# The masked exponential of a graph attention layer: PSUM bank or SBUF buffers between ScalarE and VectorE

### Which function is being tuned?

```python
def _L1_gnn_ref(x, adj_a, adj_b, W_sa, a_sa, W_gcnb, b_gcnb, Wa, ba, Wb, bb):
    type_sum_a = adj_a @ x
    ...
    h = x @ W_sa
    s_left = h @ a_sa[0, :Hd]
    s_right = h @ a_sa[0, Hd:]
    scores = s_left[:, None] + s_right[None, :]
    e = jnp.where(adj_a != 0, jnp.exp(-jax.nn.leaky_relu(scores, 0.01)), 0.0)
    attn = e / (jnp.sum(e, axis=1, keepdims=True) + 1e-05)
    x_a = attn @ h
    x_b = adj_b @ (x @ W_gcnb) + b_gcnb
    return jax.nn.sigmoid(attn_a * x_a + attn_b * x_b)
...
deg = jnp.maximum((adj != 0).astype(jnp.float32).sum(-1), 1.0)
x = _layernorm(x + _L0_gnn_ref(x, adj, deg[..., None], L0_gnn_W, L0_gnn_b), axis=-1)
x = _layernorm(x + _L1_gnn_ref(x, adj, adj, ...), axis=-1)
```

### Which lines change?

The exponential is written into the `em` buffer of its step, and VectorE's minimum and mask read and write that buffer in place. The bank `e1x` is gone. The waits that guard the reuse of an `em` buffer (its reader `elo` and the row sum, four steps back) go from VectorE's mask to ScalarE's exponential, and the exponential no longer waits for the mask of the step before.

```diff
         accA, accE = bank[2:4], bank[0:2]
-        e1x = bank[6]
...
                 act.activation(af[:, k % AF_SLOTS, :], chunk, ACT.Copy, bias=-ZERO).then_inc(s_af, 1)
-                after(act, s_em, n)
+                after(act, s_elo, n - EM_SLOTS + 1)
+                after(act, s_rs, n - EM_SLOTS + 1)
                 if not isinstance(n, int):
                     past(act)
-                act.activation(e1x[:, :], sl, ACT.Exp, bias=nsr[:, T * PACK + b:T * PACK + b + 1],
+                act.activation(em[:, k % EM_SLOTS, :], sl, ACT.Exp, bias=nsr[:, T * PACK + b:T * PACK + b + 1],
                                scale=SLOPE - 1.0).then_inc(s_e1, 1)
...
                 dve.wait_ge(s_af, n + 1)
-                after(dve, s_elo, n - EM_SLOTS + 1)
-                after(dve, s_rs, n - EM_SLOTS + 1)
-                dve.scalar_tensor_tensor(out=em[:, k % EM_SLOTS, :], in0=e1x[:, :],
+                dve.scalar_tensor_tensor(out=em[:, k % EM_SLOTS, :], in0=em[:, k % EM_SLOTS, :],
                                          scalar=qsr[:, col:col + 1], in1=af[:, k % AF_SLOTS, :].bitcast(F32),
                                          op0=ALU.min, op1=ALU.mult).then_inc(s_em, 1)
```

### What does the profiler show before the change?

One profiled execution on the slowest core, in us unless ns is written; L12 is line 12 of the kernel. 1 busy time (PEld: TensorE's weight loads), 2 busy tenths in 40 slices (PEclk: granted clock), 3 DMA queues, 4 the chain that ended last, 5 costly groups with the idle time before them and its releaser, 6 DMA issues. The chain is left out here.

```text
span 1002.7 us, 18364 instructions
## 1 busy us (share of the span) xinstructions
PE 950.5 (95%) x4490; PEld 782.4 (78%) x4490; DVE 864.0 (86%) x1702; ACT 691.0 (69%) x1266; POOL 499.8 (50%) x547
## 2 busy tenths in 40 slices
PE   4889999999999989999999999999999999999993
PEld 3668888888888768888788788788878878878873
DVE  5488888888888978799799889979979989997986
ACT  6767666666663658776767777777777777777751
POOL 1233233223322657565656656656656665656661
PEclk9999999999999999999999999999999999999997
DMA  9999989888873344543344333333323334232421
GB/s 334 320 346 301 362 259 282 267 278 268 271 220 121 105 147 185 200 137 119 141 166 148 110 117 123 112 137 109 138 99 132 114 111 140 102 141 107 146 67 49
DMA packets 54042, 176.37 MB, mean 176 GB/s; under 512 B 6354, under 2 KB 20466, under 8 KB 45170
## 3 DMA queue, kind: packets, MB, share of 16 engines
q1 hardware_dynamic: 54002, 175.94, 52.2%
HBM read 159.12 MB, written 16.79 MB: 175 GB/s over the span
## 5 line engine op out<-in xcount | busy, mean ns | idle before, releaser
L519 POOL TENSOR_TENSOR acc<-acc,em 128x512 f32<-128x512 f32 x184 | 271.6, 1476 | 182.6 <-DVE w L956 82.4
L1103 PE MATMUL bank<-X,af 128*128 128x512 f32 x1024 | 261.0, 404 | 5.6 <-DVE X L744 4.8
L902 DVE TENSOR_TENSOR elo<-em,ehi 128x512 fp32r<-128x512 f32 x256 | 260.7, 1019 | 0.0
L893 DVE SCALAR_TENSOR_TENSOR em<-bank,qsr,af 128x512 f32<-128x512 f32 x256 | 190.6, 744 | 56.5 <-ACT bank L655 53.6
L1103 PEld LDWEIGHTS bank<-X,af 128*128 128x128 f32 x1024 | 187.9, 191 | 43.4 <-issue 5.6
L655 ACT ACTIVATE bank<-slB,nsr 128x512 f32 (+1 forms) x256 | 175.1, 684 | 53.8 <-DVE em L893 51.6
L651 ACT ACTIVATE af<-adjw 128x512 fp32r (+1 forms) x256 | 161.0, 629 | 65.6 <-PE bank L1194 61.5
L1193 PE MATMUL bank<-af,xs 128*128 128x512 f32 x512 | 202.2, 395 | 2.6 <-DVE otA_lo L911 2.6
L1204 PE MATMUL bank<-ehi,xs 128*128 128x512 f32 x512 | 201.7, 394 | 3.0 <-ACT ehi L664 2.6
L1205 PE MATMUL bank<-ehi,xs 128*128 128x512 f32 x512 | 200.7, 392 | 0.0
L1194 PE MATMUL bank<-af,xs 128*128 128x512 f32 x512 | 200.2, 391 | 0.0
(11 more groups left out here) (97 smaller groups left out, 1044.4 us busy)
## 6 DMA issues: line engine op xcount, KB each, us to landing
raw<-in_adj_dram SPq DMA_DIRECT2D x128, 512.0 KB, 5.1
xs<-x_parts SPq DMA_DIRECT2D x64, 1024.0 KB, 4.8
x_parts<-x1p SPq DMA_DIRECT2D x32, 256.0 KB, 5.7
xe<-x_parts SPq DMA_DIRECT2D x32, 256.0 KB, 3.6
X_in<-in_x_dram SPq DMA_DIRECT2D x8, 512.0 KB, 8.7
xres<-in_x_dram SPq DMA_DIRECT2D x32, 128.0 KB, 4.0
adj_spill<-adjw SPq DMA_DIRECT2D x2, 2048.0 KB, 8.5
adjw<-adj_spill SPq DMA_DIRECT2D x2, 2048.0 KB, 9.7
```

What stands on the lines that cost most here:

```text
L519: pool.tensor_tensor(acc[:, :], acc[:, :], em[:, k % EM_SLOTS, :], ALU.add).then_inc(s_rs, 1)
L893: dve.scalar_tensor_tensor(out=em[:, k % EM_SLOTS, :], in0=e1x[:, :], scalar=qsr[:, col:col + 1], in1=af[:, k % AF_SLOTS, :].bitcast(F32), ...
L902: dve.tensor_tensor(elo[:, (k - 1) % EH_SLOTS, :], em[:, (k - 1) % EM_SLOTS, :], ehi[:, (k - 1) % EH_SLOTS, :].bitcast(F32), ALU.subtract) ...
L1103: ins = pe.matmul(bank[i][:, :], af0[:, unit, j * P:(j + 1) * P], X[:, unit * JU + j, :], start=(unit == 0 and j == 0), stop=(unit == UNIT ...
```

### How fast was the old version?

| | |
|---|---|
| time, median of 3 | 1003.89 us (1002.01 to 1004.25) |
| the profiled execution | 1004.53 us, span 1002.7 us |
| busy, share of the span | PE 950.5 us (95%), DVE 864.0 (86%), ACT 691.0 (69%), POOL 499.8 (50%) |
| mask, L893, DVE | 256 times, mean 744 ns |
| `elo`, L902, DVE | 256 times, mean 1019 ns |
| exponential, L655, ACT | 256 times, mean 684 ns |
| `acc`, L519, POOL | 184 times, mean 1476 ns |
| exponential waited for the mask, 420 to 960 us | 35.7 us in 68 waits |

### Did it help?

Change in run time: +8.0%.

The changed kernel takes 1082.75 us (median of 4, 1081.0 to 1086.46) against 1002.95 us for the kernel before, measured beside it. The ratio is 1.0798, with a 95% interval from 1.0779 to 1.0816: slower, by 80 us.

What follows compares the result with a forecast made beforehand. TensorE bounds the kernel before, VectorE after: 17 us other work, 43 us for 64 operations and 28 to 30 us held up, given as 89 to 91 us against 81; eight blocks add 65 to 80 us; 1078 us, range 1032 to 1118.

Steps and rivals of the forecast that it cites:

- TensorE sets the time before; freeing the exponential brings a few us at most.: Second layer, 700 to 800 us: TensorE busy 98.25 of 100 us, idle under 2 per cent; the exponential's freed wait gains little.
- The masking joins the exclusion.: With two SBUF inputs the masking, like elo, would not run while GpSimd adds; one engine runs and the other stands.
- 89 to 91 us a block, against 81.: One block of 32 steps would take 89 to 91 us on VectorE, against about 81 us for TensorE's 372 matmuls.
- 8 to 10 that were forecast: Extra us for each block of 32 steps; times eight blocks, 65 to 80 us, perhaps more with handshakes.
- 17, 43 and 28 to 30 us: VectorE per block: other work 17, 64 operations of about 0.67 us 43, held up by GpSimd's additions 28 to 30.
- VectorE, not TensorE, sets the block.: After the change VectorE's 89 to 91 us a block would exceed TensorE's 81 and become the bound.
- The rival that was named: Only plain two-tensor operations exclude GpSimd; masking falls to about 0.68 us, TensorE stays bound, about 1001 us; no separate chance.
- A drop to 0.67 us: VectorE's masking and elo, 64 operations a block, were counted at about 0.67 us each; masking from PSUM took 736 to 754 ns.

### Why was the prediction right, and where its terms were off?

The prediction was 1078 us (1032 to 1118), slower with a chance of 0.88; measured were 1082.75 us. The main cause of the slowdown is that the masking, with the exponential in SBUF, has two SBUF inputs, and that such a VectorE instruction and a GpSimd addition that reads SBUF do not run at the same time. With the masking's second operand alone put into PSUM, and all the rest of the change left in, the kernel took 1022.53 us instead of 1082.75, and the longest masking 751 instead of 1793 ns.

- **"TensorE sets the time before; freeing the exponential brings a few us at most."** That TensorE was close to the bound held: 98.25 of 100 us busy, although with GpSimd's additions cut from 512 to 8 columns the kernel before still fell from 1006.35 to 988.79 us. For the freed wait no gain was seen. The kernel before with only the exponential's buffer moved to SBUF, where the exponential still waits for the mask, took 1082.86 us against 1006.35, 7.6 per cent more, and the whole change 8.0 per cent more. But the whole change also pays for what the moved guards bring, so a small gain and that cost may offset each other there; the runs don't part the two.
- **"The masking joins the exclusion."** Right. The mean went from 744 to 1128 ns and the longest from 754 to 1793. With GpSimd's additions cut from 512 to 8 columns the changed kernel took 1001.15 us and the longest masking of the stage 754 ns; the same cut brought the kernel before only to 988.79 us.
- **"89 to 91 us a block, against 81."** A block took 91.9 us, against 81.9 before, and the 10 us between them are the upper end of the 8 to 10 that were forecast. The sum itself was not exact. Its terms (17, 43 and 28 to 30 us) add up to 88 to 90 us and not 89 to 91, and the trace has 376 matmul records a block where the prediction counted 372. The terms were off in both directions. From 500.2 to 964.6 us, five blocks of 92.9 us, VectorE was busy 427.8 us, 85.6 a block. The maskings and `elo` take 69.8 us of that and the other work 15.8, not 17. Of the 69.8 us, 45.8 are the 64 operations left alone (752 and 679 ns, the medians), not 43: the masking takes no less from SBUF. The other 24 us are time held up by GpSimd, not 28 to 30. The 7.3 us that are missing to 92.9 are idle time of VectorE, which the sum had at nothing (it was 8.3 of 82.4 us before the change).
- **"VectorE, not TensorE, sets the block."** This step failed as it was put. VectorE stayed at 90 to 93 of 100 us and TensorE at 89 to 93, where one of them as the bound would be near 100. The limit changes hands within a block. In one block, VectorE was busy 60.47 us of the 62 in which the closing calculations and most additions run (615 to 677 us). Ahead of them, from 602 to 615 us, TensorE was busy all 13 us and VectorE only 7.13. So the step holds for most of a block and not for the rest.
- **A term that the prediction didn't have:** the guards of `em`, moved from the mask on VectorE to the exponential on ScalarE. The kernel before with these guards alone moved took 1023.46 us against 1006.35, 17 us more, and TensorE's pause at a block's border grew from 0.64 to 2.37 us. The waits themselves are not shown to be the cause. No exponential waits for `elo` or a row sum in that trace; instead VectorE stands up to 1.8 us at a border with nothing shown to wait for, and more instructions are loaded (24 packets from 600 to 960 us, against 2). What ties these together was not tested. In the changed kernel the same idle time is only 4.8 us from 420 to 1020 us. That the total came out within 5 us owes something to luck: the time held up by GpSimd was put too high, and VectorE's idle time and the moved guards were left out.
- **The rival that was named**, exclusion for the plain two-tensor operation only and an end at about 1001 us, is refuted: the masking is held up just as `elo` is.

The parts as the runs give them: 64 to 68 us from the second SBUF input (64 with the second operand in PSUM; 68 by the additions, which cost the changed kernel 8.6 per cent and the kernel before 1.8) and 12 to 17 us that come with the moved guards (the first is what is left between the two kernels with small additions, the second the guards moved alone). They don't simply add, since the buffer's move alone, with no guard moved, already gave 76.5 us. There ScalarE's exponential waited 119.4 us for the mask from 420 to 960 us, against 35.7 us before the change. That this wait takes the place of the guards' cost is my reading.

### What carries over to other kernels?

Before an operand is moved from PSUM to SBUF, count the SBUF inputs of each VectorE instruction that reads it, and look at what GpSimd reads at the same time. The duration of an instruction alone won't show the price; the spread between shortest and longest of a neighbour that has two SBUF inputs already (674 to 1487 ns here, against 736 to 754) does, before anything is built. And where waits move from one engine to another, look at what else changed: here 17 us came with such a move, and the trace shows idle time with no releaser and added loads of instructions at the borders of the blocks, and not the moved waits.

### What did the runs show of the hardware that was not expected?

- The masking takes as long from SBUF as from PSUM when nothing interferes: 732 ns at the shortest with two SBUF inputs, 729 with one SBUF and one PSUM input, 733 from PSUM and `af`. A drop to 0.67 us had been expected.
- The exclusion acts on short instructions too. A GpSimd addition of 8 columns that starts during a masking takes 199 to 203 ns where the masking has one SBUF input, and 499 to 602 ns where it has two.
- Moving two waits from VectorE to ScalarE went with more loads of instructions, 52 or 53 packets in an execution instead of 28, and with idle time of VectorE at the borders of the blocks, up to 1.8 us in the kernel before with the guards moved and 4.7 us in the changed kernel with small additions. That the one causes the other is not shown.
- The granted clock was 0.98 from 700 to 800 us of the changed kernel, where TensorE was busy 91.67 us, against 1.00 before, at 98.25. A matmul of `elo` took 408 ns on the mean instead of 393 over the stage. TensorE had stood shortly before such a fall: at the border at 596 us it waited 2.49 us, and from 593 to 602 us it was granted 0.81, so a part of that stretch at the lower level, 1.2 GHz. The clock is not what the main part comes from. Over the profiled execution it was 0.974 in the changed kernel and 0.988 before, but with the masking's second operand in PSUM it was 0.972, and that execution took 1022.14 us.
